# Slice stage of a GNN and slice-attention block: the slice sums follow the logits by five passes instead of four

**Trace summary.** How to read it: one execution, slowest core, us unless ns; L and a number is a source line. 1 busy time by engine, 2 the same in 40 slices (tenths; PEclk the granted TensorE clock), 3 DMA queues, 4 the chain that set the end, 5 groups by cost and what they waited for, 6 DMA issues and landing times.

```text
span 655.1 us, 13556 instructions
## 1 busy us (share of the span) xinstructions
PE 599.1 (91%) x3806; PEld 442.1 (67%) x3806; DVE 368.5 (56%) x1031; ACT 279.2 (43%) x627; POOL 157.8 (24%) x225
## 2 busy tenths in 40 slices
PE   3988988999999999999999999999993899998892
PEld 2776877677777777777777666666661566666892
DVE  3759977786576666667522143323345777775331
ACT  2334656776676676666633010101012666653100
POOL 3182200001011011011012011011105688872241
PEclk9879999999999999999999999999996999999997
DMA  6323352201111111111117631133114565654362
GB/s 147 88 74 99 89 71 56 69 10 39 34 48 39 34 47 39 31 47 40 33 47 186 162 86 53 50 94 94 51 44 130 121 109 111 105 96 103 99 201 62
DMA packets 66968, 51.37 MB, mean 78 GB/s; under 512 B 35509, under 2 KB 62992, under 8 KB 66859
## 3 DMA queue, kind: packets, MB, share of 16 engines
q1 hardware_dynamic: 60555, 36.29, 23.1%
q0 software_dynamic: 6368, 14.51, 8.6%
HBM read 27.63 MB, written 16.54 MB: 67 GB/s over the span
## 4 chain that ended last, share of the span: by engine, by line
PE 75%; DVE 6%; issue 6%; POOL 5%; DMA 2%; SPq 2%; ACT 1%; DVEq 0%; POOLq 0%; ACTq 0%
PE ps L892 41%; PE ps L810 6%; PE ps L796 6%; PE ps L802 6%; PE ps L830 6%; PE ps L1154 5%; POOL adj L748 3%; POOL adj L733 2%; DMA work<-in_x 1%; PE ps L786 1%; PE ps L1041 1%; SPq L399 1%; DMA adj<-x_scratch 1%; PE ps L846 1%; DVE adj L1774 1%
## 5 line engine op out<-in xcount | busy, mean ns | idle before, releaser
L892 PE MATMUL ps<-y,adj 125*125 125x512 f16 x1250 | 302.0, 379 | 1.8 <-ACT adj L1215 1.8
L892 PEld LDWEIGHTS ps<-y,adj 125*125 (+1 forms) x1250 | 160.5, 136 | 76.8 <-ACT adj L1215 2.0
L1215 ACT ACTIVATE adj<-ps 128x500 f16<-128x500 f32 (+1 forms) x156 | 117.6, 757 | 58.2 <-PE ps L830 57.4
L1628 DVE SCALAR_TENSOR_TENSOR work<-ps,rcnt,work 125x256 f32<-125x256 f32 x100 | 48.2, 482 | 88.2 <-PE ps L892 63.2
L1459 DVE TENSOR_TENSOR work<-work,low_t 128x512 f16<-128x512 f16 x157 | 66.0, 420 | 23.9 <-PE ps L830 21.9
L1245 ACT ACTIVATE ps<-work 125x256 f32<-125x256 f32 x50 | 20.3, 407 | 124.1 <-DVE work L1628 124.1
L687 POOL DMA_DIRECT2D y_scratch<-work x24 | 12.9, 537 | 245.6 <-DVE work L1427 245.6
L830 PEld LDWEIGHTS ps<-work 128*128 128x128 f16 x628 | 49.4, 98 | 29.7 <-DVE work L1460 0.7
L1460 DVE TENSOR_TENSOR work<-work,key_t 128x500 f16<-128x500 f16 x157 | 64.7, 412 | 0.0
L830 PE MATMUL ps<-work 128*128 128x125 f16 x628 | 62.3, 221 | 0.1
L810 PE MATMUL ps<-wl,work 128*125 128x256 f32 x200 | 54.3, 395 | 5.0 <-DVE y L1427 4.5
(11 more groups left out here) (207 smaller groups left out, 692.7 us busy)
## 6 DMA issues: line engine op xcount, KB each, us to landing
work<-in_x SPq DMA_DIRECT2D x50, 112.0 KB
work<-xr_scratch SPq DMA_DIRECT2D x50, 112.0 KB
adj<-x_scratch SPq DMA_DIRECT2D x50, 112.0 KB
xr_scratch<-work POOLq DMA_DIRECT2D x25, 125.0 KB, 2.3
x_scratch<-work POOLq DMA_DIRECT2D x25, 125.0 KB, 2.2
out<-adj POOLq DMA_DIRECT2D x25, 125.0 KB, 2.3
y_scratch<-work POOLq DMA_DIRECT2D x24, 125.0 KB, 2.2
xr_scratch<-work SPq DMA_DIRECT2D x25, 112.0 KB
```

The source lines that it names most:

```text
L892: last = pe.matmul(ps[0:TN, j % AGG_BANKS[k], :], adj[0:TN, t, bass.ds(TN * n, TN)], y[0:TN, t, :], start=(t == 0), stop=(t == LAST))
L1215: act.activation(adj[:, :, bass.ds(g * SUB * D5, SUB * D5)].rearrange("p s (q d) -> p q s d", q=SUB), ps[:, BANK[q % GC], 0:SUB * KEYS].re ...
L1628: last = dve.scalar_tensor_tensor(out=o, in0=ps[0:TN, j % AGG_BANKS[k], half * C:(half + 1) * C], scalar=rcnt[0:TN, bass.ds(n, 1)], in1=o, ...
```

**Old kernel.**

- median of 3 runs: 660.94 us (659.1 to 663.8)
- profiled execution: 657.09 us, span 655.1 us
- TensorE busy, whole span: 599.1 us (91%)
- slice stage, busy in 520 to 530 us of the span: PE 9.46, DVE 7.74, ACT 6.39, POOL 7.83, granted TensorE clock 1.00
- POOL operations of one tile, mean: L741 (`quotient`) 1112 ns, L748 (`weight_lows`) 1150 ns, L733 (`row_lows`) 668 ns
- DVE operations of one tile, mean: L1766 692, L1769 691, L1774 676, L1758 377, L1776 203, L1775 171 ns
- waits of DVE L1766 on PE L1042, 515 to 572 us: 11.9 us, 16 times
- transposes of the weights by DMA (L532): 3.1 us from issue to landing

**Computes.**

```python
x = x + gnn(layernorm(x), edge_index, ...)
h = layernorm(x)
fx_mid = (h @ W_fx + b_fx)      # 8 heads of 64
x_mid = (h @ W_x + b_x)
slice_weights = softmax((x_mid @ W_slice + b_slice) / temp)   # 8 heads x 64 slices
slice_norm = slice_weights.sum(over nodes)
slice_token = einsum('bhnc,bhng->bhgc', fx_mid, slice_weights) / (slice_norm + 1e-5)
# attention among the 64 slices of each head, then back to the nodes with slice_weights, @ W_out, + x
```

**Change tried.**

`LAG` goes from 4 to 5. With it the loop of TensorE has 30 passes instead of 29, the row halves have 8 slots instead of 7, and the loads of the tiles run one tile further ahead.

```diff
     R = 4
-    LAG = 4
+    LAG = 5
     X_SLOTS, HALF_SLOTS, E_SLOTS = 3, LAG + 3, 3
```

**Forecast.** A four-engine loop of 7.0 us over two tiles was taken to bound the slice stage, then TensorE's 3.07 us a tile. Savings of 7.6 and about 1 us, trimmed from 8.6 to 8.2, gave 652.7 us, range 649.5 to 657.0.

**Outcome.** Run time went down by 1.6%.

The changed kernel takes 650.67 us (median of 4 runs, 649.17 to 651.99) where the kernel before takes 662.37 us beside it (4 runs, 659.1 to 664.42). The medians lie 11.7 us apart. The ratio is 0.9838 with a 95% interval of 0.9806 to 0.987: 1.6% faster, which is 10.7 us, between 8.6 and 12.8 us. The profiled execution of the changed kernel took 651.59 us, with a span of 649.7 us; the span of before was 655.1 us. These two spans differ by 5.4 us only, and that has to be explained too.

A forecast was written before the change was run, and what follows sets the result against it.

The forecast's parts named there:

- The bound before: Slice stage: a loop through four engines sets the pace, 4.81 + 2.19 = 7.0 us for two tiles, 3.49 us each.
- The bound behind: Slice stage after the change: TensorE's own work, 2.19 us plus 0.88 us for eight high sums, 3.07 us a tile.
- GpSimd and VectorE keep up, narrowly: Slice stage: GpSimd's three operations sum to 2.93 us and VectorE's six to 2.81 us a tile, under TensorE's 3.07.
- The sum: Slice stage: 7.6 us from the periods and about 1 us from tile 4, 8.6 us at most, forecast as 8.2.
- 18 periods from tile 5 to tile 23: Slice stage: each of these tile periods was to save 0.42 us, 7.6 us in all.
- Tile 4's logits: Slice stage: these no longer stand behind the first sums, saving about 1 us.
- the 0.4 us taken off for engines close to each other: Saving lowered from 8.6 to 8.2 us because three engines then run within 0.3 us of each other.
- The extra pass costs nothing in the drain: End of slice stage: the pass takes 1.3 us of TensorE after the last logits, where it waits for softmax anyway.

**Why the prediction was right.**

The change makes the kernel 1.6% faster (650.67 against 662.37 us, ratio 0.9838, interval 0.9806 to 0.987), because TensorE no longer waits for GpSimd's low weights in the slice stage: its period of a tile falls from 3.47 to 3.08 us, and the stage by 8.9 us. The prediction was 652.7 us, range 649.5 to 657.0, faster by over 1% with a chance of 0.67.

- **The bound before: a loop through four engines over two tiles, 7.0 us.** Right in its length, its two tiles and what it did; one member was wrong. TensorE's logits, VectorE's maximum, subtraction, sums and reciprocal, GpSimd's quotient and low weights, and TensorE's low sums and next logits closed a ring of 6.97 us, in steps of 3.21 and 3.77 us in turn. ScalarE was not on it: its exponential was done 2.5 us before the sums that use it, its rounding 2.3 us before the low weights. The low weights on the ring are those of two tiles before the maximum, not of one. With the extra slot and the earlier loads alone the pace stayed (65.98 us over the 19 periods from tile 4 to tile 23, against 65.97), and with the five-pass order alone it was that of the full change (58.55 us, against 58.54). When GpSimd's two operations were exchanged at four passes, TensorE's wait for the low weights vanished as well, which shows that it came from the order of that ring and not from a shortage of buffers.
- **The bound behind: TensorE's own 3.07 us.** Right. The chain of waits lies wholly on TensorE, the mean period is 3.08 us, and a sixth pass changed nothing (58.55 us over the 19 periods).
- **GpSimd and VectorE keep up, narrowly, at 2.93 and 2.81 us a tile.** The conclusion held, but VectorE's size was off. Busy times from before left out that its eight-column multiply (L1775) grows when it begins inside a GpSimd operation: 167 ns on average before, 454 ns after, 851 ns with the two GpSimd operations exchanged. After the change VectorE is busy, this waiting included, for 28.76 of the 30 us between 530 and 560 us. In the exchanged kernel the multiply waits for GpSimd's low weights in every tile, and GpSimd's quotient and next low weights wait for the multiply; this ring of 3.35 us holds the pace there.
- **The sum.** 18 periods from tile 5 to tile 23 were to save 7.6 us; they saved 7.44. Tile 4's logits, no longer behind the first sums, were to save about 1 us; the traces give 1.5. Together 8.9 us by the traces, against 8.6 at most and 8.2 as forecast; the 0.4 us taken off for engines close to each other was not worked out from anything and was not needed.
- **The extra pass costs nothing in the drain.** Right: from the logits of tile 23 to the end it is 69.85 us in both traces, and in both TensorE waits 0.44 us for the rounding of the last tile's weights ahead of the last sums.
- **What the prediction did not have: the head of the stage.** Whether VectorE's third normalisation meets GpSimd's row of clears decides over 3.1 us in one execution (0.41 us against 3.51). It hit the profiled execution of after and not that of before, so that these two spans differ by 5.4 us only. It hit two of the six traces with the clears in their old place, one with four passes and one with five; that does not say how often it happens. With the clears held back in both kernels the difference of the medians is 9.3 us (658.93 and 649.64), close to the stage's 8.9.
- **The time.** The timed difference is 10.7 us by the ratio, from 8.6 to 12.8. The stage's 8.9 us lies inside that interval, the forecast saving of 8.2 us just below it. Whether the rest is more than chance in the head, the clock and the stages ahead stays open.

**What to carry to other kernels.**

When engines run unrolled loops in fixed order, add up the ring from one engine's output through the others and back, and divide it by the number of tiles that it spans: if that exceeds the busiest engine's own work per tile, the ring sets the pace. Here one more pass of distance took it off the path (7.0 us over three tiles is 2.3 us, under TensorE's 3.07), and a second one was worth nothing. The wait showed as a short idle time before one operation, in every second tile, while TensorE looked nearly full (9.46 of 10 us busy). Before moving an operation on GpSimd instead, look at which VectorE operations it will overlap: here a tiny one grew from 0.17 to 0.87 us and closed a ring of its own.

**What the runs showed of the hardware.**

- A VectorE multiply of two SBUF operands, 125x8, takes 0.17 us by itself and 0.87 us when it begins 0.31 us into a GpSimd subtraction of 1.15 us on SBUF (once 1.14 us, when it began 0.05 us into it); it then ends with that operation, within 0.03 us.
- A VectorE `tensor_scalar` of 125x256 f32 that began in the same moment as a GpSimd subtraction (500.21 us) was shut out not for that subtraction alone (0.67 us) but over the eight clears behind it, 3.51 us in all; another trace has 3.45 us. Where it began 0.36 us ahead of GpSimd it took 0.41 us; where it met the subtraction with the clears held back it took 0.62 and 0.89 us.
- The granted clock of TensorE was 0.50, its 1.2 GHz level, between 500 and 510 us of the trace after, behind 8 us in which it waited for the load of the biases, and 1.00 from 515 us on. The step from the first to the second logits took 4.34 us at the lower level; in the execution of the five-pass order alone, whose granted clock was 0.95 from 509 to 512 us, it took 2.74 us.
